# 168 of 832 gathered tiles picked by TensorE masks, as one stream that begins in the softmax

## The chip, the cores and the metric

One core of a Trainium2 chip. The metric is the device time of one execution in microseconds. The kernel before takes 7449.73 us (median of 3 runs, 7446.31 to 7466.89).

## What is computed

Two blocks of a graph network over 3125 nodes of 64 values and 103,125 edges, sorted by destination. The first is a relational layer: a row of a table of node and relation products is fetched per edge, multiplied by the edge's weight, and summed by destination. The second has five attention layers (two heads) one behind the other:

```python
edge_emb = (edge_attr_full @ eW.T + eb).reshape(-1, HEADS, C)
xt = x @ W
x_j = xt[src_f].reshape(-1, HEADS, C) + edge_emb
x_i = xt[dst_f].reshape(-1, HEADS, C)
alpha = (jnp.concatenate([x_i, x_j], axis=-1) * att[None]).sum(-1)
alpha = jax.nn.leaky_relu(alpha, NEG_SLOPE)
amax = jax.ops.segment_max(alpha, dst_f, num_segments=N)[dst_f]
ex = jnp.exp(alpha - amax)
denom = jax.ops.segment_sum(ex, dst_f, num_segments=N)[dst_f] + 1e-16
out = jax.ops.segment_sum(x_j * (ex / denom)[..., None], dst_f, num_segments=N)
return out.mean(axis=1) + b
```

Both blocks sit behind a layer norm and a relu and are added to their input; a relu stands between the attention layers.

## The kernel before

**Tiles.** Edges lie in slots: 832 tiles of 128 slots, 8 tiles to a group (G), 104 groups, four passes (NIT) of 26 groups (TURN). Nodes are 25 blocks (NB) of 128. Each tile belongs to one block of destinations, so that summing a tile is one product of its 128x128 one-hot of destinations with the tile's 128 weighted rows, added up in PSUM at the tile's block (`add_tile`, line 905).

**Stages.** A preparation sorts edges into slots (61 to 1220 us). The relations stage (1380 to 2371 us) goes through all 104 groups once: POOL gathers a row of table 0 for each slot (line 569, `area`), DVE multiplies by the edge weights (L1401) and builds what the later layers read back from DRAM: one-hots of the source's low 7 bits (L1381, 16-bit), of its block (L1382), of the destination (L1389), and masks (L1413). Then come five attention layers of about 1010 us. In each: node products and table 1 into DRAM; the hots stage, where PE multiplies source scores by the loaded low one-hots (L1046) and DVE picks by the block's one-hot and sums (L1489, L1495); the softmax, a chain of scans over 104 rows on DVE with five small transposes on PE for the carries (L1057, L1059), with sums in `run_total` in SBUF, then reciprocals (L1550), and transposes of the weights and loops back to slots (L1064, L1071); ten matmuls that zero the accumulators (L1077); and the accumulate loop.

**The accumulate loop.** For each group POOL gathers 7 of 8 tiles from table 1 (`ring`, one indirect DMA for a tile, 182 a pass, 728 a layer). The last tile of a group is fetched by PE (`PE_TILES`): 25 matmuls of a mask (128 sources of one block against 128 slots) with the 16-bit parts of the node rows (L946), 3 that turn the result (L953), and a product with the layer's weights (L958), with a copy by ACT behind each; ACT's last copy puts the rows into the ring (L1787). Three masks are in SBUF at a time, reloaded by ACT as they come free, and by SP at the start of each pass (`load_masks`). DVE weights the rows (L1593, L1597), PE scatters them (L905), two groups behind at most. In `add_up` PE's order is written out: a pick, the turn of the tile before, four tiles scattered, its weights, four more.

**POOL and its gates.** The ring holds one pass. POOL gathers on, and at groups 0, 2, 4, 8 and 13 of a pass it waits until DVE has staged the indices of a group of the pass before (`GATES`, lines 535 and 566), which DVE does behind its last read of that group's rows (L1603 in the loop, L1405 in the relations stage). Group 13 of a pass waits for group 25, the last, of the pass before.

```python
GATES = {0: 1, 2: 3, 4: 7, 8: 12, 13: TURN - 1}
PE_TILES = [(G - 1,) for _ in range(TURN)]
```

## Time and profile before

| | |
|---|---|
| median of 3 runs | 7449.73 us |
| the profiled execution | 7454.63 us |
| its span | 7452.8 us |
| PE busy | 4856.8 us, 65% |
| DVE busy | 4308.4 us, 58% |
| POOL busy | 5370.7 us, 72% |
| ACT busy | 560.5 us, 8% |
| mean granted TensorE clock | 0.722 of full |
| chain that ended last | POOL 53%, issue 21%, PE 13%, DVE 7%, DMA 5% |

Busy time leaves out an engine's issue of DMAs, so that POOL, which does little but issue gathers, is full at about three quarters; the chain has it with the issue time beside it. Shares over the whole span mix stages with different limits, and the rows further down are taken stage by stage. Times in a timeline are microseconds from the start of the span.

### The profile page before, as it was taken

The numbers are of one execution on the slowest core, as the hardware profiler recorded it, in microseconds if no ns is written. First come the engines' busy times: TensorE is split into PE (matmuls) and PEld (weight loads), VectorE is DVE, ScalarE is ACT, GpSimd is POOL, SyncE is SP. The second block draws the span as 40 slices with busy tenths as digits, with TensorE's granted clock in tenths as the row PEclk, the third lists the DMA queues.
The fourth block names the chain that finished last, engine by engine and source line by source line (L and its number), as shares of the span: only waits on it lengthen the run. The fifth ranks groups of instructions, "written<-read, shape, count | busy, mean of one in ns | idle before, by whom it ended". The sixth has DMA issues, their size and how long they took to land.

```text
span 7452.8 us, 142117 instructions
## 1 busy us (share of the span) xinstructions
PE 4856.8 (65%) x44667; PEld 4257.9 (57%) x44668; DVE 4308.4 (58%) x12259; ACT 560.5 (8%) x1797; POOL 5370.7 (72%) x5654
## 2 busy tenths in 40 slices
PE   4655555354444479776498764897765977639876
PEld 3544444344443468665487654786654866538866
DVE  8555554777766765335764338653367643485533
ACT  0000000000000011010011010110000110101100
POOL 0777775777776777776777767777767777677776
PEclk9555555555555789786698767897777987669987
DMA  4222224466665767556586546775575765558754
GB/s 85 64 70 71 70 70 123 142 206 199 186 187 173 235 196 236 163 170 182 158 248 204 166 123 213 216 237 165 154 226 148 241 189 169 146 172 245 228 166 129
DMA packets 839651, 1261.87 MB, mean 169 GB/s; under 512 B 382726, under 2 KB 493856, under 8 KB 837807
## 3 DMA queue, kind: packets, MB, share of 16 engines
q1 hardware_dynamic: 513878, 615.06, 27.4%
q0 software_dynamic: 172896, 274.67, 15.5%
q10 hardware_dynamic: 152385, 365.80, 14.4%
q8 instruction: 282, 4.62, 0.3%
q14 instruction: 210, 1.72, 0.1%
HBM read 1079.08 MB, written 175.91 MB: 168 GB/s over the span
## 4 chain that ended last, share of the span: by engine, by line
POOL 53%; issue 21%; PE 13%; DVE 7%; DMA 5%; SPq 1%; ACT 0%; DVEq 0%; POOLq 0%; ACTq 0%
POOL ring L569 32%; POOL slots L539 11%; POOL area L569 10%; PE ps L905 4%; PE ps L946 3%; DMA hi_hot_n<-hihot_dram 3%; PE ps L1011 1%; PE ps L1046 1%; DVE sj_part L1495 1%; DVE picked_n L1489 1%; DVE run_total L1550 1%; PE ps L958 1%; PE ps L1032 1%; DMA fill_dram<-empty_fill 1%; PE ps L953 0%
## 5 line engine op out<-in xcount | busy, mean ns | idle before, releaser
L569 POOL DMA_INDIRECT ring<-tab,idx_stage x3640 | 3587.4, 986 | 1095.0 <-issue 1091.8
L905 PE MATMUL ps<-sums_in,onehot 128*128 128x100 f32 x8320 | 1357.9, 314 | 556.7 <-DVE sums_in L1597 556.5
L905 PEld LDWEIGHTS ps<-sums_in,onehot 128*128 128x128 f32 x8320 | 1171.9, 218 | 686.9 <-issue 605.4
L1593 DVE TENSOR_TENSOR ps<-ring,ps 128x256 f32<-128x256 f32 (+2 forms) x1560 | 531.6, 341 | 1681.3 <-DMA ring<-tab,idx_stage 1099.1
L946 PE MATMUL ps<-h_parts,mask_in_sb 128*128 128x192 bf16 x13000 | 1287.2, 262 | 0.0
L946 PEld LDWEIGHTS ps<-h_parts,mask_in_sb 128*128 128x128 fp8e4 x13000 | 1170.1, 105 | 18.2 <-issue 1.6
L569 POOL DMA_INDIRECT area<-tab,idx_stage x832 | 800.6, 962 | 250.7 <-issue 249.1
L539 POOL DMA_INDIRECT slots<-payload,pos x806 | 800.4, 993 | 235.0 <-issue 223.3
L1046 PE MATMUL ps<-s_src,lo_hot_n 128*128 128x50 bf16 x12480 | 422.8, 195 | 274.3 <-DMA hi_hot_n<-hihot_dram 258.6
L1046 PEld LDWEIGHTS ps<-s_src,lo_hot_n 128*128 128x128 bf16 x12480 | 397.5, 103 | 299.5 <-issue 185.6
L905 PE MATMUL ps<-area 128*128 128x64 f32 x1664 | 380.8, 423 | 277.9 <-DVE area L1401 277.9
L905 PEld LDWEIGHTS ps<-area 128*128 128x128 f32 x1664 | 361.8, 329 | 299.7 <-issue 299.7
L1593 DVE TENSOR_TENSOR weighted<-ring,ps 128x256 f32<-128x256 f32 (+2 forms) x1560 | 505.0, 324 | 0.0
L863 PE MATMUL ps<-nothing 128*128 128x1 bf16 x827 | 150.1, 181 | 526.7 <-DVE ea_turned L1377 237.0
L863 PEld LDWEIGHTS ps<-nothing 128*128 128x128 bf16 x827 | 105.0, 127 | 645.9 <-DVE ea_turned L1377 267.6
L1597 DVE TENSOR_TENSOR sums_in<-ps,weighted 128x256 f32<-128x256 f32 x1040 | 441.1, 424 | 35.7
L1413 DVE TENSOR_SCALAR mask_sb<-src_in_sb,iota_blk 128x256 fp8e4<-128x256 uint16 x1300 | 408.3, 389 | 0.0
L813 PE MATMUL ps<-snap,lo_hotT 128*128 128x25 f32 x1650 | 366.7, 389 | 2.0
L813 PEld LDWEIGHTS ps<-snap,lo_hotT 128*128 128x128 f32 x1650 | 357.6, 331 | 8.4
L535 POOL TENSOR_TENSOR gate<-gate 128x1 int32<-128x1 int32 x234 | 54.3, 232 | 418.7 <-DVE pos L1237 182.5
L1489 DVE TENSOR_TENSOR picked_n<-ps,hi_hot_n 128x400 f32<-128x400 f32 x520 | 270.6, 568 | 129.2 <-PE ps L1046 94.7
L1773 ACT CAST src_parts<-ps 128x192 bf16<-128x192 f32 x520 | 165.4, 318 | 1822.0 <-PE ps L946 1819.6
(298 smaller groups left out, 5266.0 us busy)
## 6 DMA issues: line engine op xcount, KB each, us to landing
onehot<-onehot_dram SPq DMA_DIRECT2D x520, 512.0 KB
mask_in_sb<-mask_dram ACTq DMA_DIRECT2D x460, 400.0 KB
lo_hot_n<-lohot_dram SPq DMA_DIRECT2D x260, 512.0 KB
ring<-tab,idx_stage POOLq DMA_INDIRECT x3640
onehot_dram<-area ACTq DMA_DIRECT2D x104, 512.0 KB
row_in<-rows_dram SPq DMA_DIRECT2D x75, 704.0 KB
mask_dram<-mask_sb ACTq DMA_DIRECT2D x52, 800.0 KB, 3.9
ea_in_sb<-ea_dram SPq DMA_DIRECT2D x624, 64.0 KB
```

Of the source, the lines that this page charges most:

```text
L539: pool.indirect_dma_start(slots, bass.IndirectOffsetOnAxis(ap=pos[0:rows, q, k:k + 1], axis=0), payload[0:rows, q, k * W_PAY:(k + 1) * W_P ...
L569: pool.indirect_dma_start(ring_rows[:, starts[j] + u, :], None, table, bass.IndirectOffsetOnAxis(ap=idx_stage[:, t:t + 1], axis=0),).then_ ...
L813: mm = nc.tensor.matmul(bank(3 + q, TE, NB, k * NB), lo_hotT[:, q, k, :], snap[:, q, k, :], start=True, stop=True)
L863: nc.tensor.matmul(bank(b, P, 1, BANK - 1), nothing16[:], nothing16[:, 0:1], start=True, stop=True)
L905: return nc.tensor.matmul(ps[:].rearrange("p k c -> p (k c)")[:, bass.ds(off, sums_in.shape[1])], onehot, sums_in, start=False, stop=True, ...
L946: mm = nc.tensor.matmul(pe_rows(k), mask_in_sb[:, k % MASKS, b, :], h_parts[:, :, b, :], start=(b == 0), stop=(b == NB - 1))
L1046: mm = nc.tensor.matmul(bank(4 + q % LH, P, HEADS * NB, u * HEADS * NB), lo_hot_n[:, q, u * P:(u + 1) * P], s_src3[:, k, :, :].rearrange(" ...
L1413: last = V.tensor_scalar(mask_sb[:, c, :, b, :], src_in_sb[:, c, :, :], iota_blk[:, b:b + 1], None, ALU.is_equal, saturate=False)
L1489: V.tensor_tensor(sj_picked[:, q % LH, :, :, :], bank(4 + q % LH, P, G * HEADS * NB).rearrange("p (u h b) -> p u h b", u=G, h=HEADS), hi_h ...
L1593: order.step(V.tensor_tensor(place, rows[:, :, head * D:(head + 1) * D], weights_ps[:, head, u0:u1].unsqueeze(2).to_broadcast([P, u1 - u0, ...
L1597: last = V.tensor_tensor(sums_in[:, q, half * (G // 2):(half + 1) * (G // 2), 0:D], first_head, weighted[:, half], ALU.add)
L1773: nc.scalar.copy(src_parts[:, k % 2, :], pe_rows(k)).then_inc(rows_split, 1)
```

## The change

It does six things.

1. 16 of the 26 groups of a pass have two tiles fetched by PE (tiles 3 and 7), the others one: 42 a pass, 168 a layer. POOL gathers 166 a pass, 664 a layer. Picked tiles have 42 places in the ring. The gates stay.
2. The picks are one stream over the passes, 21 tiles ahead of the scatter. The first 21 of a layer are issued between the transposes of the softmax (`LEAD_PARTS`), the loop of each pass then picks 42, the last pass, written out behind the loop, 21. Masks are loaded ahead once a layer; ACT places a tile in `place_tile`.
3. The low one-hots are 8 bits wide, in DRAM and SBUF.
4. The softmax's running sums are in PSUM (`running`, four banks); the last products are made per head.
5. The space for masks comes from the residual, which goes to DRAM (`x_dram`) and comes back at the end. Table 1 is stored in seven batches.
6. Masks are built one by one as 16-bit values and packed to 8 bits by ACT; in the relations stage each of 26 groups builds one or two (`MASKS_AT`).

The core of the diff, with the constants:

```diff
-PE_TILES = [(G - 1,) for _ in range(TURN)]
+PE_TILES = [(G // 2 - 1, G - 1) if j * 16 % 26 < 16 else (G - 1,) for j in range(TURN)]
 PE_TURN = sum(len(us) for us in PE_TILES)
 PE_AT = [sum(len(us) for us in PE_TILES[:j]) for j in range(TURN + 1)]
 PE_GROUP = [j for j in range(TURN) for _ in PE_TILES[j]]
-PE_RING = 3
+PE_RING = PE_TURN
+NPE = NIT * PE_TURN
+LEAD_PARTS = (1, 5, 2, 6, 2, 3, 2)
+LEAD = sum(LEAD_PARTS)
+EXP_AT = sum(LEAD_PARTS[:3]) + 2
 MASKS = 3
```

The picks on PE:

```diff
+            def pick_tile(l, i, k, follows):
+
+                pick(l, i, k, 0, 8)
+                if follows:
+                    turn_picked(l, i, k - 1)
+                pick(l, i, k, 8, 16)
+                if follows:
+                    apply_weights(l, i, k - 1)
+                pick(l, i, k, 16, NB)
+
...
+                for n in range(tiles):
+                    pick_tile(l, i, LEAD + n, n > 0)
+                    scatter((n + 1) * (TURN * G) // PE_TURN - G // 2)
+                turn_picked(l, i, LEAD + tiles - 1)
+                scatter(tiles * (TURN * G) // PE_TURN)
+                apply_weights(l, i, LEAD + tiles - 1)
                 scatter(TURN * G)
...
                 for r in range(5):
+                    pick_ahead(LEAD_PARTS[r])
                     pe.wait_ge(carry_cols, l * 5 + r + 3)
                     nc.tensor.transpose(bank(7, P, P), carry_col[:], ident[:]).then_inc(carry_turned, 1)
                     pe.wait_ge(carry_rows, l * 5 + r + 1)
                     nc.tensor.transpose(bank(7, P, P, P), carry_row[:], ident[:]).then_inc(carry_back, 1)
 
                 for h in range(HEADS):
+                    pick_ahead(LEAD_PARTS[5 + h])
+                    if h == 1:
+                        turn_picked(l, 0, LEAD - 1)
                     arrived(weights_ready, l * HEADS + h + 1, 2 * h)
                     for u in range(G):
                         mm = nc.tensor.transpose(bank(2 * h + u // 4, P, NG, (u % 4) * NG), scores[:, h, u * P:(u + 1) * P],
                                                  ident[0:NG, 0:NG])
...
-                    add_up(l, i)
+                with pe.Fori(0, NIT - 1) as i:
+                    add_up(l, i, PE_TURN)
+                add_up(l, NIT - 1, PE_TURN - LEAD)
 
 
```

The gathers on POOL, the loads of one-hots on SP, and table 1:

```diff
-                    for u in range(tiles[j]):
+                    for n, u in enumerate(tiles[j]):
                         t = j * G + u
                         pool.indirect_dma_start(
...
                         ).then_inc(gathered[j], 16)
 
             pool.wait_ge(tab0_out, 16 * (NB + 1))
             with order.loop(NIT, len(GATES)) as i:
-                gather(tab0_rows, ring0, i, [G] * TURN, range(0, TURN * G, G))
...
                             fill_dram, bass.IndirectOffsetOnAxis(ap=start_row[:, b:b + 1], axis=0),
                             node_terms[:, b, :], None).then_inc(fill_out, 16)
-                arrived(tab1_out, l * 16 + 16)
+                arrived(tab1_out, l * (16 * SB) + 16 * SB)
                 with order.loop(NIT, len(GATES)) as i:
-                    gather(tab1, ring_rows, (l + 1) * NIT + i, POOL_N, POOL_AT)
+                    gather(tab1, ring_rows, (l + 1) * NIT + i, POOL_TILES, POOL_AT)
...
                         pair = slice(2 * q, 2 * q + 2)
-                        sp.dma_start(lo_hot_n[:, pair, :],
+                        sp.dma_start(lo_hot_n[:, pair, :].bitcast(F32),
                                      lohot_dram[bass.ds(i * LB + 2 * q, 2)].rearrange("g p s -> p g s")
...
+            def store_rows(l, n):
+
+                b0, nb = NODE_BATCHES[n]
+                act.wait_ge(node_copied, l * HALVES + min(2 * n + 2, HALVES))
+                act.dma_start(tab1[b0 * P:(b0 + nb) * P].rearrange("(b p) c -> p b c", p=P), xt_rows[:, b0:b0 + nb]
+                              ).then_inc(tab1_out, 16)
```

The relations stage on DVE and the packing on ACT:

```diff
-                    order.step(V.tensor_scalar(lo_hot0[:, q, :], lo_in_sb[:, q, :], iota_col[:, 0:1], None, ALU.is_equal))
+                    order.settle()
+                    order.step(V.memset(gate8[:], 0.0))
+                    order.step(V.tensor_scalar(lo_hot0[:, q, :], lo_in_sb[:, q, :], iota_col[:, 0:1], None, ALU.is_equal,
+                                               saturate=False))
                     V.tensor_tensor(hi_hot0[:, q, :].rearrange("p (u b) -> p u b", u=G),
...
-
-                        dve.wait_ge(src_in[c], i * (PAIRS[c] * 32) + (j // 4 + 1) * 32)
-                        dve.wait_ge(masks_out[c], i * (PAIRS[c] * 16) + (j // 4) * 16 + 16)
-                        V.memset(gate2[:], 0.0)
+                    for k in MASKS_AT[j]:
+                        dve.wait_ge(src_in[k % 2], i * (8 * PE_TURN) + k // 2 * 16 + 16)
+                        dve.wait_ge(masks_packed, i * PE_TURN + k + 1)
                         for b in range(NB):
-                            last = V.tensor_scalar(mask_sb[:, c, :, b, :], src_in_sb[:, c, :, :], iota_blk[:, b:b + 1], None,
-                                                   ALU.is_equal, saturate=False)
+                            last = V.tensor_scalar(mask_wide[:, k % 2, b, :], src_in_sb[:, k % 2, :], iota_blk[:, b:b + 1], None,
+                                                   ALU.is_equal)
                         last.then_inc(masks_made, 1)
             V.memset(gate2[:], 0.0).then_inc(dve_stage, 1)
...
                     act.dma_start(onehot_dram[bass.ds(i * TURN + j, 1)].rearrange("o p s -> (o p) s"),
                                   onehot0[:, j % 2].rearrange("p u e -> p (u e)")).then_inc(onehot_out[j % 2], 16)
-                    if j % 2 == 0:
-                        c = j // 2 % 2
-                        act.wait_ge(masks_made, i * (TURN // 2) + j // 2 + 3)
-                        act.dma_start(mask_dram[bass.ds(i * PE_TURN + PE_AT[j], 2)].rearrange("k p c -> p k c"),
-                                      mask_sb[:, c].rearrange("p k b e -> p k (b e)").bitcast(F32)).then_inc(masks_out[c], 16)
+                    for k in MASKS_AT[j]:
+                        act.wait_ge(masks_out[k % 2], i * (8 * PE_TURN) + k // 2 * 16 + 16)
+                        act.wait_ge(masks_made, i * PE_TURN + k + 3)
+                        nc.scalar.copy(gate_act[:, 1:2], gate_act[:, 0:1])
+                        nc.scalar.copy(mask_sb[:, k % 2], mask_wide[:, k % 2], saturate=False).then_inc(masks_packed, 1)
+                        act.wait_ge(masks_packed, i * PE_TURN + k + 3)
+                        act.dma_start(mask_dram[bass.ds(i * PE_TURN + k, 1)].rearrange("o p c -> (o p) c"),
+                                      mask_sb[:, k % 2].rearrange("p b e -> p (b e)").bitcast(F32)).then_inc(masks_out[k % 2], 16)
```

The softmax:

```diff
-        scores, running, total = scores_all[:], run_total[:, 0], run_total[:, 1]
+        scores, total = scores_all[:], total_all[:]
+        running = ps[0:NG, 0:2 * HEADS, :].rearrange("p (h k) c -> p h (k c)", h=HEADS)
+        masks_sb = (x_masks[:, 0], x_masks[:, 1], last_mask[:])
...
                     order.link(V.tensor_scalar(running[:, h, :], total[:, h, :], 1e-16, None, ALU.add))
                     order.link(V.reciprocal(running[:, h, :], running[:, h, :]))
+                    last = V.tensor_tensor(loops[:, h, :], loops[:, h, :], running[:, h, :], ALU.mult)
+                    if h == 1:
+                        last.then_inc(loops_ready, 1)
                     V.tensor_tensor(scores[:, h, :], scores[:, h, :], running[:, h, :],
                                     ALU.mult).then_inc(weights_ready, 1)
-                V.tensor_tensor(loops, loops, running, ALU.mult).then_inc(loops_ready, 1)
```

Placing the tiles on ACT:

```diff
+            def place_tile(l, i, k):
+
+                first = l * NPE + i * PE_TURN
+                act.wait_ge(masks_used, l * MASK_STEPS + MASKS + i * PE_TURN + k + 1)
+                nc.scalar.copy(src_parts[:, k % 2, :], pe_rows(k)).then_inc(rows_split, 1)
+                if not isinstance(i, int) or i * PE_TURN + k + MASKS < NPE:
+                    act.dma_start(masks_sb[k % MASKS].rearrange("p b e -> p (b e)").bitcast(F32),
+                                  mask_dram[bass.ds(i * PE_TURN + k + MASKS, 1)].rearrange("o p c -> (o p) c")
+                                  ).then_inc(masks_in[k % MASKS], 16)
+                act.wait_ge(rows_turned, first + k + 1)
+                nc.scalar.copy(src_rowsT[:, k % 2, :], pe_rowsT(k)).then_inc(rows_copied, 1)
+                act.wait_ge(xt_made, first + k + 1)
+                turn, n = divmod(k, PE_TURN)
+                if not isinstance(i, int) or i > 0:
+                    act.wait_ge(sums_ready, ((l + 1) * NIT + i + turn - 1) * TURN + PE_GROUP[n] + 1)
+                nc.scalar.copy(ring_rows[:, POOL_AT[TURN] + n, :], pe_xt(k)).then_inc(xt_placed, 1)
...
                 act.dma_start(filled[0:NG].rearrange("g s c -> g (s c)"),
                               fill_dram[0:SL].rearrange("(g s) c -> g (s c)", g=NG)).then_inc(fill_in, 16)
+                for k in range(EXP_AT):
+                    place_tile(l, 0, k)
                 arrived(shifted, l + 1)
                 nc.scalar.activation(scores, scores, ACT.Exp)
                 loops = filled[0:NG, :, HEADS:]
                 nc.scalar.activation(loops, loops, ACT.Exp).then_inc(exp_done, 1)
...
                 for h in range(HEADS):
                     act.wait_ge(loops_turned, l * HEADS + h + 1)
                     nc.scalar.copy(loop_vals[:, h, :].rearrange("p (k c) -> p k c", k=2),
                                    ps[:, 4 + 2 * h:6 + 2 * h, 0:NT // 2]).then_inc(loops_copied, 1)
```

**DVE in the relations stage**, behind a group's sums, where `mask_sb` (before) or `mask_wide` (after) is the mask, and each name with x25 is one piece for each block of nodes. Before, in every second group:

```order
L1405 COPY idx_stage<-idx 128x8
L1409 ISA
L1410 ISA
L1411 MEMSET gate 128x1
L1413 TENSOR_SCALAR mask_sb<-src_in_sb,iota_blk 128x2x128 x25
L1376 REGISTER_ALU
L1377 COPY ea_turned<-ps 128x128
```

After, in a group that has two masks:

```order
L1452 TENSOR_TENSOR area<-area,ps 128x512
L1456 ISA
L1456 COPY idx_stage<-idx 128x8
L1459 REGISTER_ALU
L1461 TENSOR_SCALAR mask_wide<-src_in_sb,iota_blk 128x128 x25
L1458 REGISTER_ALU
L1459 REGISTER_ALU
L1461 TENSOR_SCALAR mask_wide<-src_in_sb,iota_blk 128x128 x25
```

A run of 25 pieces made two masks at once, in 8 bits, in half of the groups; now a run makes one, in 16 bits, and there are one or two runs in every group.

**PE in the softmax**, around the second pair of carry transposes. Before, the pairs stand alone:

```order
L1059 MATMUL ps<-ident,carry_row 128x128
L1056 REGISTER_ALU
L1057 MATMUL ps<-ident,carry_col 128x128
L1058 REGISTER_ALU
L1059 MATMUL ps<-ident,carry_row 128x128
```

After, the second pair has picks ahead of it and behind it (L941 picks with the masks in `x_masks` or `last_mask`, L950 turns, L877 is the product with nothing that stands at a wait):

```order
L941 MATMUL ps<-h_parts,last_mask 128x192 x9
L1099 REGISTER_ALU
L1100 MATMUL ps<-ident,carry_col 128x128
L1101 REGISTER_ALU
L1102 MATMUL ps<-ident,carry_row 128x128
L937 REGISTER_ALU
L876 REGISTER_ALU
L877 MATMUL ps<-nothing 128x1
L941 MATMUL ps<-h_parts,x_masks 128x192 x8
L950 MATMUL ps<-ident,src_parts 64x128 x3
L941 MATMUL ps<-h_parts,x_masks 128x192 x8
```

The transposes that DVE waits for stand in PE's order behind six picks by then, the product with nothing at each marking a wait for masks.

## Rows read from the trace of the kernel before

**Rows 1.** Windows: us, busy by engine, granted clock, DMA share, GB/s
```profile
1380.00:2371.00 991.00, 476.09 (x2066) 424.18 (x2064) 726.61 (x2185) 0.00 (x0) 749.63 (x803) 0.50 0.63 194
3445.00:3585.00 140.00, 88.14 (x2496) 83.16 (x2496) 107.17 (x156) 0.92 (x1) 106.39 (x117) 0.77 0.98 301
3585.00:3687.00 102.00, 21.61 (x77) 13.58 (x78) 83.95 (x70) 5.59 (x6) 84.32 (x59) 0.53 0.21 57
3687.00:3816.00 129.00, 126.15 (x1206) 113.81 (x1205) 80.95 (x331) 21.77 (x78) 98.01 (x108) 1.00 0.83 245
```

**Rows 2.** Groups by line, POOL, behind the last gate of pass 1, layer 2
```profile
L569 POOL DMA_INDIRECT ring<-tab,idx_stage x455 | 429.5, 944 | 137.3 <-issue 137.3
```

**Rows 3.** Timeline of POOL, layer 2: start, us, what, idle before
```profile
3815.98 0.19 POOL L535 TENSOR_TENSOR gate<-gate 128x1 int32<-128x1 int32 x1 [0.42 <-DVE idx_stage L1603]
...
4384.26 0.94 POOL L569 DMA_INDIRECT ring<-tab,idx_stage  x1 [0.30 <-issue]
```

**Rows 4.** Timeline of PE in pass 0, and at the start of pass 1
```profile
3698.24 2.22 PE L946 MATMUL ps<-h_parts,mask_in_sb 128*128 128x192 bf16 x25
3700.40 0.35 PE L953 MATMUL ps<-ident,src_parts 128*64 128x128 bf16 x3
3700.68 1.14 PE L905 MATMUL ps<-sums_in,onehot 128*128 128x100 f32 x8
3701.75 0.48 PE L958 MATMUL ps<-w_now,src_rowsT 64*128 64x128 f32 x2
3702.16 1.14 PE L905 MATMUL ps<-sums_in,onehot 128*128 128x100 f32 x8
3703.13 0.17 PE L863 MATMUL ps<-nothing 128*128 128x1 bf16 x1
...
3821.78 3.81 PE L946 MATMUL ps<-h_parts,mask_in_sb 128*128 128x192 bf16 x25
```

**Rows 5.** Groups by line in the relations stage
```profile
L569 POOL DMA_INDIRECT area<-tab,idx_stage x786 | 746.0, 949 | 237.0 <-issue 235.5 <-DVE idx_stage L1405 1.2
L1413 DVE TENSOR_SCALAR mask_sb<-src_in_sb,iota_blk 128x256 fp8e4<-128x256 uint16 x1300 | 408.3, 389 | 0.0
...
L1377 DVE COPY ea_turned<-ps 128x128 f32<-128x128 f32 x104 | 29.5, 284 | 206.3 <-PE ps L890 195.8 <-issue 10.4
```

**Rows 6.** Timeline of DVE in the relations stage (the same start in three windows, short to long)
```profile
1505.78 0.48 DVE L1381 TENSOR_SCALAR lo_hot<-lo_in_sb,iota_col 128x1024 bf16<-128x1024 bf16 x1
1506.17 0.36 DVE L1382 TENSOR_TENSOR hi_hot<-ps,src_hi 128x200 bf16<-128x200 f32 x1
...
1508.95 0.33 DVE L1413 TENSOR_SCALAR mask_sb<-src_in_sb,iota_blk 128x256 fp8e4<-128x256 uint16 x1
...
1508.95 0.86 DVE L1413 TENSOR_SCALAR mask_sb<-src_in_sb,iota_blk 128x256 fp8e4<-128x256 uint16 x3
...
1508.95 7.55 DVE L1413 TENSOR_SCALAR mask_sb<-src_in_sb,iota_blk 128x256 fp8e4<-128x256 uint16 x24
```

**Rows 7.** Timeline of DVE at the kernel's start
```profile
7.01 0.17 DVE L1119 TENSOR_SCALAR ident<-iota_row,iota_col 128x128 f32<-128x128 f32 x1
7.10 0.28 DVE L1120 TENSOR_SCALAR ident<-iota_row,iota_col 128x128 bf16<-128x128 f32 x1
7.30 0.28 DVE L1121 TENSOR_SCALAR before<-iota_row,iota_col 128x128 f32<-128x128 f32 x1
```

**Rows 8.** Groups by line in the hots stage of layer 2
```profile
L1046 PE MATMUL ps<-s_src,lo_hot_n 128*128 128x50 bf16 x2496 | 88.1, 198 | 54.3 <-DMA hi_hot_n<-hihot_dram 50.4 <-DVE picked_n L1489 3.6
```

**Rows 9.** Timeline of PE at the end of the softmax of layer 2
```profile
3679.99 6.99 PE L1077 MATMUL ps<-zeros 128*128 128x500 f32 x10
...
3686.84 0.33 PE L946 MATMUL ps<-h_parts,mask_in_sb 128*128 128x192 bf16 x2
```

**Rows 10.** Timeline of DVE, softmax of layer 2
```profile
3655.15 0.69 DVE L1549 TENSOR_SCALAR run_total<-run_total 104x1024 f32<-104x1024 f32 x1
...
3662.47 1.23 DVE L1551 TENSOR_TENSOR scores_all<-scores_all,run_total 104x1024 f32<-104x1024 f32 x1
```

183 lines of the change are left out of this document (92 added, 91 removed).

## The prediction

> **What bounds the kernel now.** I read the windows first, one stretch per stage, then the groups of instructions with what ended their idle time, then the timelines of the engines that a window shows nearly full. The stretches in rows 1 are the relations stage and, of the second of five alike layers, the picking of scores by one-hots (the hots stage), the softmax, and the first pass of the accumulate loop. The reader is to see in each which engine or transfer has no room. In the relations stage POOL is busy 750 of 991 us, yet its 786 gathers stand behind one another with only issue time between them: 746.0 us busy and 235.5 us of issue [rows 5], 1.25 us from one to the next. So POOL sets that stage, and DVE, busy 727 us, waits. In the hots stage the DMA engines are busy 0.98 of the time [rows 1] and PE waits for the one-hots 50.4 us [rows 8]. The softmax is a chain on DVE. Pass 0 of the loop is PE's (126 of 129 us busy), and from then on it is POOL: 455 gathers, 429.5 us busy and 137.3 us of issue, 1.25 us each [rows 2]. The point that matters most is where these two meet: POOL runs ahead in its ring, and at the last gate of pass 1 (that of group 13, which waits for DVE to stage group 25 of pass 0) it has arrived just in time: 0.42 us of wait at 3815.98 [rows 3]. After that gate it gathers without a pause until 4385.20 [rows 3].
>
> **The loop, per layer.** POOL issues 664 gathers where it issued 728: 64 x 1.25 = 80 us less. It would all be won if POOL had no gate. But the gate at group 13 of pass 1 now comes later. On PE a picked tile costs 2.16 (25 mask matmuls) + 0.28 (turn) + 0.41 (weights) + 0.03 = 2.88 us, and eight scattered tiles (1.07 + 0.97), 0.255 each [rows 4]. Pass 0 is now 26 x 2.88 + 208 x 0.255 = 128 us, and the trace has 3815.98 - 3686.84 = 129.1 [rows 3, 9]; the price holds. After the change the same pass on PE is 42 x 2.88 + 208 x 0.255 = 174 us, since the stream goes on with pass 1's tiles while pass 0 is scattered. DVE stages group 25 when group 23 is scattered, some 6 us ahead of PE's end: 168 us. Then POOL has 83 gathers of pass 1 and 2 x 166 left, 415 x 1.25 = 519 us, before 455 x 1.25 = 569. From the first pick counted to the last gather: 168 + 519 = 687 against 129 + 569 = 698, so **-11 us per layer**, not -80. PE's whole loop, 147 x 2.88 + 832 x 0.255 = 636 us, stays under 687, so PE is not the last bound behind that gate. DVE has two short instructions more in groups with two tiles, hidden while a group takes POOL at least 6 x 1.25 us. PE no longer stops at the end of a pass for masks; that was hidden behind POOL already.
>
> **Ahead of the loop, per layer.** (a) Hots stage: low one-hots in 8 bits take 512 KB to 256 KB per pair of groups, 13.6 MB of the 42 MB that 301 GB/s x 140 us makes [rows 1], so DMA needs 95 us. DVE is next: busy 107 us [rows 1], with the jumps of its loop some 120: **-19**. (b) The first pick of the loop waits for the softmax. 21 picks are issued between its transposes. PE is busy 21.6 of 102 us there [rows 1]; 21 picks take 60 us at full clock, and at half each is 1.6 longer (3.81 against 2.22 for 25 matmuls [rows 4]). I take the delays as a half-finished pick ahead of some transposes: +1.9, +1.3 and some 1.3 more, **+4.5**. Below, nothing (PE always through); above, rival C. (c) The running sums in PSUM: the two additions of 0.69 us [rows 10] I put at 1.22 there, what the product of as many elements beside them takes [rows 10], and half a microsecond for the rest (bounds: nothing, and twice this): **+1.5**. (d) Ten zero matmuls, 6.99 us [rows 9], run at full clock behind so many picks: **-3**. Together -16. POOL's own start, earlier by up to 4 us, since table 1 is stored in batches, is hidden behind the gate. With the loop: **-27 per layer, -136 over five**; I hold anything from -45 to -180 for possible.
>
> **The relations stage.** Here masks are built for later. Before: 52 pairs x 25 pieces of 2x128 elements, 8-bit out. After: 168 masks x 25 pieces of 128, 16-bit out, packed by ACT. The trace has no such piece, so the price comes from three rows of the same operation with a column operand. 128 elements: 7.10 to 7.30, 0.20 us [rows 7]. 256: one takes 0.33 to its end and three 0.86, so one follows another after (0.86 - 0.33) / 2 = 0.26 [rows 6]. 1024 in 16 bits both ways: 1505.78 to 1506.17, 0.39 [rows 6]. The first two differ by 0.065 for 128 elements, 0.5 ns each; so 0.13 us is fixed. 0.39 - 0.13 over 1024 is 0.26 ns each, double that rate. A 128-element 16-bit piece is 0.13 + 0.033 = **0.162 us**. Ends: 0.09 (what passed between 7.01 and 7.10, for the first of them) and 0.196 (no gain by 16 bits). I take 0.162, which both kinds of row give. In all 4200 x 0.162 = 680 us against 1300 x 0.262 = 341.
>
> Beside gathers it is more: 24 pieces take 7.55 us, (7.55 - 0.33) / 23 = 0.314 each, where the first three come at 0.26 [rows 6]. That is a sixth of the time lost; for 168 masks in 104 groups, 25 x 0.162 x 1.615 = 6.54, over 0.84 gives 7.8 us; I keep 7.7. A group without its masks is (726.6 - 408.3) / 104 = 3.06 us of work [rows 1, 5]; the 8-bit one-hot of 1024 elements adds 0.27, a memset and its drain 0.1, mask starts 0.1. So DVE has **11.2 us per group**, POOL 8 x 991 / 786 = 10.1. DVE takes the stage over: 104 x 11.18 = 1163, some 12 for loop jumps, 1175 against 991: **+184**. The waits that DVE has now, 206.3 us for the turned features [rows 5], are within that: each group has a mask after its sums, and PE turns the next features behind it, in 4 us. ACT, which packs them, does nothing now in this stage (busy 0.00 [rows 1]) and would have to take over 6 us a mask to hold it up. The break-even of the whole change is a piece of 0.149 us.
>
> The Trainium skill, page "VectorE: DVE Perf Modes", section "The TRN2 errata — SBUF-src ops pay a fixed extra latency per instruction", has 58 + elements/rate cycles at 0.96 GHz; for the piece that is an estimate of 94 ns, and 127 ns for the 128-element row. By it DVE would stay under POOL, and the sum would lose its +184. This case's row, 0.20 us, is half again as long as the rule makes it, so here the row is taken.
>
> **At nothing:** the residual's trip to DRAM (issued by ACT in the relations stage, 0.8 MB, back while the last layer ends; uncovered some 5 us once); masks loaded as one stream (DMA is busy 0.83 in pass 0 [rows 1], with 1.6 times the masks but a pass 1.35 times as long about 0.8); table 1 in seven stores; the products split per head.
>
> **Sum.** 7454.6 (the profiled execution, span 7452.8) - 136 + 184 = 7502; the median of the runs is 5 below it, so **7497**.
>
> **Rivals.**
> A, faster: mask pieces cost near 0.10 us, and the relations stage stays POOL's. Its mechanism: what is fixed in rows 7 and 6 is a wait for the column operand that streams of equal instructions overlap. It decides below 0.149. For it: the first of the three equal ones gives way to the next after 0.09 us [rows 7]. Against: the second takes 0.20, and 25 equal pieces in a row pay it in rows 6. Time: 7450 - 136 = 7314. By the rule of the Trainium skill's page named above it would come out on this side too.
> B: the gate at group 13 doesn't hold POOL, and the loop gains its 80 us: 7450 + 184 - 5 x (80 + 4) = 7214, the 4 being POOL's earlier start. Against: POOL arrives at it on the microsecond now, and PE's pass grows.
> C: PE at half clock in the softmax. It was 0.53 there with PE busy 21.6 of 102 us [rows 1]. If 21 picks don't raise it, each costs some 1.6 us more, 21 x 1.6 = 34 us per layer on the chain: 7497 + 170 = 7667. For it: picks come in bunches with waits between.
> D: 16-bit masks come at 0.5 ns an element, 0.196 us a piece: group 12.7 us, 7497 + 155 = 7652. Against: the 1024-element row, of the same operation, with bf16 in; here the input is uint16.
> The change does less than it says where DVE or PE, not POOL, holds a stretch; that is the forecast itself.
>
> **How the numbers follow.** Forecast 0.58 (its own range 7430 to 7560), A 0.16, B 0.04, C 0.09, D 0.13. What a measurement of this kernel tells from no change is 0.3%, 7427 to 7472. Faster: A, B and 0.04 of the forecast, 0.24. Same: 0.14, the forecast's low end. Slower: 0.62. The range 7300 to 7620 holds A and most of the forecast, and leaves out B, C and half of D.
>
> **What would show it.** In the changed profile: mean spacing of the mask pieces (0.16 right, 0.10 A, 0.20 D); POOL waiting for DVE's staged groups in the relations stage, which ends near 2555; a hots stage of about 120 us with DMA clearly below 0.98; POOL idle at the last gate of pass 1 for DVE, some 40 us, and at no other for long; the granted clock in the softmax near 1, with the chain 5 us longer, not 34. The prediction is wrong if the relations stage ends where it did, or if layers shorten by more than 40 us.

## The result, and the profile after

The changed kernel takes **7406.40 us** (median of 5 runs, 7401.79 to 7409.16) where the one before takes 7449.73: a ratio of 0.9938 (95% interval 0.9924 to 0.9953), 43 us or 0.6% faster. The forecast was 7497, slower; the time lies in its range, on the other side of no change. The profiled execution took 7409.16 us, its span is 7407.5.

From the page of the profile after, busy time by engine, and the chain that ended last:

```profile
PE 5540.9 (75%) x54847; PEld 4777.2 (64%) x54848; DVE 4650.4 (63%) x15857; ACT 1327.1 (18%) x3093; POOL 5016.0 (68%) x5334
...
POOL 34%; DVE 21%; issue 20%; PE 19%; DMA 4%; DVEq 1%; ACT 0%; SPq 0%; POOLq 0%; ACTq 0%
```

POOL's share of the chain has fallen from 53% to 34%, DVE's has risen from 7% to 21% and PE's from 13% to 19%. Where the time went is read stage by stage. The table has, in microseconds, the mean over the five layers (first row: once); the borders are starts of instructions in both traces: of DVE's first one-hot of low bits (L1381 before, L1431 after) for the relations stage, of the multiply by block one-hots (L1489, L1537) for the hots stage, of the zero matmuls (L1077, L1124), and of the copies that stage a group's indices (L1603, L1651) for groups 25 and 103.

| stretch | before | after | difference |
|---|---|---|---|
| start of the relations stage to the first hots stage | 1045.9 | 1099.8 | +54 |
| hots stage | 132.1 | 125.1 | -7.0 |
| softmax, to the first zero matmul | 97.9 | 103.7 | +5.8 |
| zero matmuls | 6.1 | 5.9 | -0.2 |
| last zero matmul to group 25 staged | 129.2 | 167.2 | +38.0 |
| from there to group 103 staged | 580.3 | 525.1 | -55.2 |
| from there to the next hots stage, or the end | 59.6 | 58.6 | -1.0 |

Five layers: 5 x (-19.8) = -99. With the relations stage +54: -45, which is the difference of the two spans, 7407.5 - 7452.8. The windows of the profile after that answer to [rows 1], in the same columns (relations stage, hots stage, softmax and pass 0 of layer 2):

```profile
1380.00:2424.00 1044.00, 479.88 (x2079) 427.94 (x2079) 1036.65 (x5114) 490.15 (x334) 768.24 (x803) 0.50 0.63 198
3474.00:3600.00 126.00, 82.26 (x2518) 78.47 (x2514) 105.47 (x155) 0.73 (x1) 95.96 (x105) 0.83 0.81 219
3600.00:3708.00 108.00, 88.34 (x727) 69.53 (x728) 89.07 (x87) 23.14 (x69) 73.72 (x62) 0.86 0.47 139
3708.00:3876.00 168.00, 167.75 (x1671) 146.19 (x1670) 79.91 (x349) 34.02 (x121) 79.98 (x89) 1.00 0.69 220
```

In the relations stage DVE is busy 1037 of 1044 us: it has taken the stage over. POOL doesn't wait for it, which the forecast had named as a sign: it gathers from 1310.6 to 2385.6 us without a wait at a gate, and DVE ends behind it. DMA is down to 0.81 in the hots stage, PE is at 0.86 of full clock in the softmax instead of 0.53, and pass 0 is PE's still, at full clock, but 168 us long. The groups that answer to [rows 5]:

```profile
L583 POOL DMA_INDIRECT area<-tab,idx_stage x786 | 765.5, 974 | 237.3 <-issue 237.2
L1461 DVE TENSOR_SCALAR mask_wide<-src_in_sb,iota_blk 128x128 bf16<-128x128 uint16 x4179 | 706.6, 285 | 0.0
...
L1425 DVE COPY ea_turned<-ps 128x128 f32<-128x128 f32 x103 | 28.9, 281 | 3.5 <-issue 3.5
```

and the timeline of DVE there, a group with two masks and one with one:

```profile
1502.41 8.41 DVE L1461 TENSOR_SCALAR mask_wide<-src_in_sb,iota_blk 128x128 bf16<-128x128 uint16 x50
...
1514.03 4.20 DVE L1461 TENSOR_SCALAR mask_wide<-src_in_sb,iota_blk 128x128 bf16<-128x128 uint16 x25
```

50 pieces end after 8.41 us; a lone one lasts 0.24, so they follow at (8.41 - 0.24) / 49 = 0.167 us (0.24 by the same view cut to one piece). Behind POOL's last gather, at 2385.6, 50 pieces stand as follows:

```profile
2408.01 8.22 DVE L1461 TENSOR_SCALAR mask_wide<-src_in_sb,iota_blk 128x128 bf16<-128x128 uint16 x50
```

That is (8.22 - 0.24) / 49 = 0.163 each without gathers. The forecast of 0.162 for a piece was right, and the sixth that it added for POOL's gathers isn't there. DVE no longer waits for the turned features (3.5 us of idle against 206.3). POOL at the last gate of pass 1, in layer 2, and what it does from there on, for [rows 3] and [rows 2]:

```profile
3874.70 0.19 POOL L549 TENSOR_TENSOR gate<-gate 128x1 int32<-128x1 int32 x1 [46.48 <-DVE idx_stage L1651]
```

```profile
L583 POOL DMA_INDIRECT ring<-tab,idx_stage x415 | 391.8, 944 | 125.1 <-issue 125.0
```

46.48 us of wait where there were 0.42, and then 415 gathers in 391.8 + 125.1 us. It isn't the only wait, as the forecast had it: at the four gates ahead of this one POOL waits 17.4, 2.8, 8.8 and 1.9 us in layer 2.

### The profile page after: what moved, and what is told of

The parts are those of the page before. It is cut to its first block, busy times and chain, and to the rows that moved or that the text cites. A ratio compares the mean times of both kernels' runs of the same rounds, so it can differ in the third digit from the quotient of the medians.

```text
span 7407.5 us, 169604 instructions
## 1 busy us (share of the span) xinstructions
PE 5540.9 (75%) x54847; PEld 4777.2 (64%) x54848; DVE 4650.4 (63%) x15857; ACT 1327.1 (18%) x3093; POOL 5016.0 (68%) x5334
## 4 chain that ended last, share of the span: by engine, by line
POOL 34%; DVE 21%; issue 20%; PE 19%; DMA 4%; DVEq 1%; ACT 0%; SPq 0%; POOLq 0%; ACTq 0%
POOL ring L583 23%; POOL slots L553 11%; DVE mask_wide L1461 9%; PE ps L941 8%; PE ps L919 4%; DVE sj_part L1543 2%; DVE picked_n L1537 2%; PE ps L957 1%; PE ps L1044 1%; DMA hi_hot_n<-hihot_dram 1%; PE ps L950 1%; DVE ps L1598 1%; DMA onehot<-onehot_dram 1%; PE ps L1065 1%; PE ps L1079 1%
## 5 line engine op out<-in xcount | busy, mean ns | idle before, releaser
L583 POOL DMA_INDIRECT ring<-tab,idx_stage x3320 | 3219.5, 970 | 1004.4 <-issue 1002.4
L941 PE MATMUL ps<-h_parts,x_masks 128*128 128x192 bf16 x14000 | 1464.3, 251 | 0.0
L1626 DVE TENSOR_TENSOR sums_in<-ea_in_sb,ps 128x256 f32<-128x256 f32 x520 | 219.9, 423 | 1582.5 <-PE ps L919 1230.9
L941 PEld LDWEIGHTS ps<-h_parts,x_masks 128*128 128x128 fp8e4 x14000 | 1108.3, 99 | 121.3 <-issue 5.3
L877 PE MATMUL ps<-nothing 128*128 128x1 bf16 x1407 | 245.8, 175 | 734.1 <-DVE ea_turned L1425 315.3
L941 PE MATMUL ps<-h_parts,last_mask 128*128 128x192 bf16 x7000 | 724.5, 248 | 0.0
L877 PEld LDWEIGHTS ps<-nothing 128*128 128x128 bf16 x1407 | 161.9, 115 | 867.3 <-DVE ea_turned L1425 345.9
L1461 DVE TENSOR_SCALAR mask_wide<-src_in_sb,iota_blk 128x128 bf16<-128x128 uint16 x4200 | 710.1, 284 | 0.0
L1641 DVE TENSOR_TENSOR ps<-ring,ps 128x192 f32<-128x192 f32 (+2 forms) x1880 | 585.5, 311 | 120.0 <-DMA ring<-tab,idx_stage 101.9
L941 PEld LDWEIGHTS ps<-h_parts,last_mask 128*128 128x128 fp8e4 x7000 | 540.5, 98 | 60.5 <-issue 1.2
L1641 DVE TENSOR_TENSOR weighted<-ring,ps 128x192 f32<-128x192 f32 (+2 forms) x1880 | 552.5, 294 | 0.0
L1755 ACT CAST mask_sb<-mask_wide 128x3200 fp8e4<-128x3200 bf16 x168 | 479.3, 2853 | 0.0
## 6 DMA issues: line engine op xcount, KB each, us to landing
row_in<-rows_dram SPq DMA_DIRECT2D x75, 704.0 KB
```

The source lines that it names most:

```text
L583: pool.indirect_dma_start(ring_rows[:, starts[j] + n, :], None, table, bass.IndirectOffsetOnAxis(ap=idx_stage[:, t:t + 1], axis=0),).then_ ...
L877: nc.tensor.matmul(bank(b, P, 1, BANK - 1), nothing16[:], nothing16[:, 0:1], start=True, stop=True)
L941: mm = nc.tensor.matmul(pe_rows(k), masks_sb[k % MASKS][:, b, :], h_parts[:, :, b, :], start=(b == 0), stop=(b == NB - 1), skip_group_chec ...
L1461: last = V.tensor_scalar(mask_wide[:, k % 2, b, :], src_in_sb[:, k % 2, :], iota_blk[:, b:b + 1], None, ALU.is_equal)
L1626: V.tensor_tensor(edge_sums[:, :, :, 0:EF], ea_in_sb[:, q, :].rearrange("p (t f) -> p t f", t=G).unsqueeze(2) .to_broadcast([P, G, HEADS, ...
L1641: order.step(V.tensor_tensor(place, rows[:, :, head * D:(head + 1) * D], weights_ps[:, head, u0:u1].unsqueeze(2).to_broadcast([P, u1 - u0, ...
```

## The experiments

In each the changed kernel or the one before is edited for one purpose; of longer edits the core is shown. "Layer" is the mean over five, by the borders of the table. Times are medians; the kernel before, run beside them, had medians of 7448.8 to 7450.0.

**1. More gates.** In the changed kernel:

```diff
-GATES = {0: 1, 2: 3, 4: 7, 8: 12, 13: TURN - 1}
+GATES = {0: 1, 2: 3, 4: 7, 8: 12, 13: 16, 17: 20, 21: TURN - 1}
```

> The changed kernel with two more gates on POOL: group 13 of a pass waits for group 16 of the pass before (not 25), 17 for 20, 21 for 25. Theory (POOL is held at group 13 until PE has done pass 0): its one wait of 47 us per layer goes or falls under 10 us, and PE becomes the bound: three passes of 181 us and a last one of 21 picks, some 113, so that the loop takes about 664 us from the last zero matmul where it took 692: 28 us per layer, 140 in all, 7266 us. Rival (the last gathers are held by the DMA queues or by DVE, and only wait elsewhere): the 47 us show up behind other waits, within 20 us of 7406. The relations stage stays at 1044 us in both.

Measured: **7298.75 us**, 0.9799 of the kernel before (0.9785 to 0.9812), 108 us less than the changed kernel. POOL's waits for staged groups in the loop of layer 2 (in all, times, longest), of the changed kernel and of this one:

```profile
POOL gate L549 <- DVE idx_stage L1651: 77.4, 5, 46.5
```

```profile
POOL gate L549 <- DVE idx_stage L1651: 32.7, 4, 18.1
```

Both windows begin at the last zero matmul. The wait of 46.5 us is gone and those at the early gates have stayed. The loop takes 167.7 + 505.5 = 673 us, 19 less than 692, where 664 was expected; a layer is 19.6 us shorter by the borders of the table, 98 in all, and of the few microseconds that are left most lie in the preparation, which the edit doesn't touch. The windows of passes 1, 2 and 3 show why:

```profile
3875.00:4056.00 181.00, 173.75 (x1699) 151.22 (x1697) 84.95 (x370) 34.99 (x124) 137.77 (x151) 0.98 0.75 232
4056.00:4237.00 181.00, 179.24 (x1774) 155.63 (x1772) 87.25 (x380) 36.60 (x130) 137.77 (x151) 1.00 0.77 239
4237.00:4370.00 133.00, 109.24 (x955) 95.45 (x955) 83.80 (x346) 16.86 (x58) 67.12 (x73) 0.93 0.61 188
```

Passes 1 and 2 are PE's, 174 and 179 us busy of 181. In the last one, 21 picks long, PE is done with picks half-way; in the rest it waits 12.4 us for DVE's sums and 5.0 for loads of one-hots. POOL no longer ends the loop: in layer 2 its last gather ends 32 us ahead of the staging of group 103 (4325.2 and 4357.3), where in the changed kernel it was 5.6 us (4394.1 and 4399.7). The gate held the loop, and PE stands right behind it.

**2. 8-bit one-hots alone**, in the kernel before (building, storing, loading; one wait of PE for two groups):

```diff
-            lo_hot0 = sb("lo_hot0", [P, 2, GS], BF16, zero)
+            lo_hot0 = sb("lo_hot0", [P, 2, GS], FP8, zero)
...
-                lo_hot_n = sb("lo_hot_n", [P, LB, GS], BF16, stage)
+                lo_hot_n = sb("lo_hot_n", [P, LB, GS], FP8, stage)
```

> The kernel before with 8-bit low one-hots alone (building, storing, loading, and PE's wait ahead of them for a pair of groups). Theory (before the change POOL is busy without a pause from the first gather of a layer to its last, so that nothing ahead of the loop counts): the hots stage falls from 132 to 125 us, POOL's spans of 940 us per layer stay, and the time is within 10 us of 7450; the relations stage stays at 991. Rival (the stages ahead of the loop add up, as the prediction had it): 7 us off each of five layers, about 7415.

Measured: **7459.49 us**, 1.0013 (1.0004 to 1.0022). The hots stage of layer 2, in a window with the columns of the others:

```profile
3444.00:3570.00 126.00, 80.73 (x2450) 77.06 (x2450) 100.59 (x150) 3.05 (x2) 96.21 (x105) 0.80 0.81 215
```

DMA is at 0.81 as in the changed kernel, and the stage falls from 132.1 to 123.9 us. But from group 25 to 103 the loop takes 588.3 instead of 580.3: all 8 us are given back. POOL gathers from its first tile of table 1 to its last, 941 to 942.5 us per layer where it took 940.4 to 940.6 before, and starts no earlier (3444.57 and 3444.64 in layer 2). Why the run is 10 us slower than the kernel before is open.

**3. 30 picked tiles a pass.** In the changed kernel:

```diff
-PE_TILES = [(G // 2 - 1, G - 1) if j * 16 % 26 < 16 else (G - 1,) for j in range(TURN)]
+PE_TILES = [(G // 2 - 1, G - 1) if j * 4 % 26 < 4 else (G - 1,) for j in range(TURN)]
```

> The changed kernel with two tiles of a group picked in 4 groups of a pass, not 16: 30 picked tiles a pass, 120 in all. Theory (gate at group 13): pass 0 ends 34 us earlier but POOL has 30 gathers more behind the gate (445 x 1.25 = 556), so the loop keeps about 690 us; the relations stage has 8.3 us of DVE per group, under POOL's 10.1, and goes back to 991: 7406 - 53 = about 7350. Rival (each tile taken off POOL wins 1.25 us): 48 gathers more per layer cost 60 us each layer, 7406 - 53 + 300 = 7650.

Measured: **7414.25 us**, 0.9953 (0.9938 to 0.9968): 8 us more than the changed kernel, not 56 less and not 244 more. The relations stage to the first hots stage is 36 us shorter than in the changed kernel, where 53 were expected. DVE has slack there again:

```profile
1378.00:2383.00 1005.00, 475.45 (x2062) 423.69 (x2060) 839.68 (x3885) 348.17 (x236) 763.21 (x802) 0.50 0.60 185
```

What is missing lies with POOL, whose gathers set the stage again: from 1380 us on they stand 1.275 us apart, start to start, beside the new mask pieces, and 1.256 in the kernel before, so that 832 of them take 15 us more.

In a layer group 25 is staged at 140.7 us (134 was expected; DVE leads by less when fewer picks stand between), and from there it is 562.2, the 445 gathers of 1.25 us and 6 behind them. The loop is 11 us longer than with 42 tiles, so the theory holds in kind: 48 gathers more per layer cost 11 us, not 60.

**4. Masks in 8 bits**, in the changed kernel: the same 128-element pieces, at the lower rate, with a memset on DVE ahead of each mask.

```diff
-            mask_wide = sb("mask_wide", [P, 2, NB, P], BF16, zero)
+            mask_wide = sb("mask_wide", [P, 2, NB, P], FP8, zero)
```

> The changed kernel with the mask pieces written in 8 bits (128 elements still), ACT copying 8 bits to 8, and one memset on DVE ahead of each mask. Both theories: without gathers beside it a piece takes 0.196 us instead of 0.163. Theory A (the loss of a sixth beside POOL's gathers, which the changed kernel doesn't show, belongs to 8-bit output): about 0.23 a piece, a group 3.3 + 1.615 x 25 x 0.23 = 12.7 us, the relations stage 1330 us, 7690 in all. Theory B (it belongs to the length of the piece of 256): about 0.20, a group 11.5, the stage 1205 us, 7565 in all.

Measured: 7529.37 us (one run). DVE's timeline, 25 pieces of one mask, and POOL's gathers in the stage:

```profile
1498.58 5.13 DVE L1463 TENSOR_SCALAR mask_wide<-src_in_sb,iota_blk 128x128 fp8e4<-128x128 uint16 x25
...
L584 POOL DMA_INDIRECT area<-tab,idx_stage x786 | 776.1, 987 | 237.1 <-issue 236.0 <-DVE idx_stage L1457 0.6
```

(5.13 - 0.28) / 24 = 0.20 us a piece, 0.28 being what one lasts. That is theory B: 8-bit output alone loses next to nothing to gathers (0.196 a piece behind POOL's last gather). The stage is 136 us longer than in the changed kernel, 168 x 25 x (0.199 - 0.166) = 139 by the means over all pieces beside gathers. The theory's 7565 was 36 us too high all the same.

**5. More gates and 36 tiles.** The gates of the first run and `j * 10 % 26 < 10`.

> The changed kernel with the three-gate version of the end of a pass (13 waits for 16, 17 for 20, 21 for 25) and 10 of 26 groups with two picked tiles: 36 a pass, 144 in all. If what the first runs say holds (relations stage: DVE's group of 3.3 us and 4.15 per mask against POOL's gathers; layers: PE's 2.88 us per picked tile in every pass against POOL's 1.25 per gather from its first one on), the relations stage has 3.3 + 1.385 x 4.15 = 9.05 us per group and is POOL's again, near 995 us (45 less than the changed kernel); in a layer PE's passes take some 165 us and POOL, with 688 gathers of 1.25 and some 40 us of early gate waits, ends some 663 us behind the zero matmuls, so that the loop stays at 665 to 675. About 7240. If instead picks are what pays, 24 fewer of them per layer cost 30 us each layer, about 7410.

Measured: **7214.51 us**, 0.9684 (0.9670 to 0.9697): 235 us under the kernel before and 192 under the changed one. The relations stage to the first hots stage is 1069.9 us (1099.8), 30 us less and not the 45 expected: POOL's gathers stand 1.281 us apart there, as in the changed kernel, and not 1.256. A layer is 953 us in the mean, 33 less than in the changed kernel, with group 25 staged at 154.6 and 506.9 us behind it. POOL's waits from its first gather of layer 2 to its last:

```profile
POOL gate L549 <- DVE node_terms L1515: 29.4, 4, 26.9
POOL gate L549 <- DVE idx_stage L1651: 17.2, 3, 10.1
```

Apart from the fills at the layer's start it waits 17.2 us, and its last gather ends 5 us ahead of the staging of group 103 in each layer (4296.5 and 4301.6 in layer 2): POOL ends the loop again, with little idle time.

**6. More gates in the kernel before**, the edit of the first run.

> The kernel before with the two more gates alone. Theory (there POOL never waits at group 13, 0.42 us at most): no gain, within 10 us of 7450, the loop stays at 704 to 717 us from the last zero matmul. Rival (finer gates free something besides the wait of pass 0, so that their 107 us in the changed kernel don't speak for PE's pass): 20 us or more off.

Measured: **7456.61 us**, 1.0011 (1.0002 to 1.0020); from group 25 to 103 it is 581.5 us (580.3). With 26 picks a pass the gate costs nothing; the 108 us of the first run come from the changed kernel's longer pass 0.

**7. Three tiles ahead instead of 21**, in the changed kernel:

```diff
-LEAD_PARTS = (1, 5, 2, 6, 2, 3, 2)
+LEAD_PARTS = (1, 1, 0, 1, 0, 0, 0)
 LEAD = sum(LEAD_PARTS)
-EXP_AT = sum(LEAD_PARTS[:3]) + 2
+EXP_AT = sum(LEAD_PARTS[:3])
```

> The changed kernel with 3 tiles picked ahead in the softmax instead of 21 (gates as in the changed kernel). Theory (group 13's gate): the softmax gets back 3 to 5 us of its 5.8; pass 0 still has 42 picks and 208 scatters and ends at 167 to 172; PE's last pass has 39 picks and 165 us instead of 113, so PE ends at 695 and no longer behind POOL's 692: within 10 us of 7406 in all. Rival (the picks in the softmax are the gain of the change): the 18 tiles move into the loop and cost 52 us per layer, about 7660.

Measured: **7469.39 us**, 1.0026 (1.0017 to 1.0036), 63 us more than the changed kernel: neither. Windows of the softmax and of the last pass of layer 2:

```profile
3600.00:3710.00 110.00, 30.45 (x302) 24.31 (x298) 92.95 (x78) 7.16 (x13) 81.26 (x69) 0.60 0.26 76
4250.00:4435.00 185.00, 176.91 (x1739) 154.06 (x1737) 91.49 (x389) 35.89 (x128) 116.50 (x125) 1.00 0.70 218
```

The last pass has 39 picks, PE is busy 177 of 185 us, and the loop ends at 708 us instead of 692: it is PE's now, 13 us later than I had it, since passes 1 and 2 take 181 to 187 us where 42 picks and 208 scatters make 174. 4 to 6 us of that are PE idle at the start of a pass, where the profile shows nothing that it waits for. That is 16 us per layer, about what the run costs.

The softmax gets nothing back (103.4 against 103.7), by two changes that nearly cancel. Ahead of the additions of [rows 10] it is 1.7 us shorter in the mean; a pick still stands ahead of the first carry transpose, with 1.90 us of wait in layer 2. Behind them it is 1.3 us longer: PE's clock is at 0.60 in the softmax, not 0.86, and the eight transposes of the second head's weights, in layer 2 of the changed kernel and of this one, are

```profile
3697.25 0.91 PE L1110 MATMUL ps<-ident,scores_all 104*128 104x104 f32 x8
```

```profile
3704.30 1.63 PE L1110 MATMUL ps<-ident,scores_all 104*128 104x104 f32 x8
```

**8. Pieces of one mask**, in the kernel before:

```diff
-                            last = V.tensor_scalar(mask_sb[:, c, :, b, :], src_in_sb[:, c, :, :], iota_blk[:, b:b + 1], None,
-                                                   ALU.is_equal, saturate=False)
+                            for g in range(2):
+                                last = V.tensor_scalar(mask_sb[:, c, g, b, :], src_in_sb[:, c, g, :], iota_blk[:, b:b + 1],
+                                                       None, ALU.is_equal, saturate=False)
```

> The kernel before with each mask piece of 2x128 elements written as two of 128 (8 bits still): 2600 pieces. The question is where the 0.05 us a piece goes that the kernel before loses beside gathers. Theory (the form of the piece, two masks in one): the pieces stand 0.198 apart on average as in the fourth run, hardly above the 0.196 without gathers, DVE has 4.95 us per group for them and stays under POOL: the relations stage at 991 us. Rival (something else of the kernel before, such as its DMAs or ACT's idleness): a late piece of 0.4 us once per gather, a mean of 0.23.

Measured: 7518.7 us (one run). DVE's timeline:

```profile
1499.43 0.29 DVE L1377 COPY ea_turned<-ps 128x128 f32<-128x128 f32 x1 [3.97 <-PE ps L890]
...
1502.75 9.91 DVE L1414 TENSOR_SCALAR mask_sb<-src_in_sb,iota_blk 128x128 fp8e4<-128x128 uint16 x49
```

(9.91 - 0.28) / 48 = 0.20 us a piece: as expected no loss of the kind of [rows 6]. But the relations stage is 61 us longer, which I had not seen: in groups without masks DVE waits 3.97 us for PE's turned features, so two groups are 13.15 + 7.08 = 20.2 us of DVE's time, 1050 for 52 pairs. From the first group staged to the last the stage has 1049 us where it had 988.

**9. Two masks side by side**, in the kernel before, so that 256 elements are one run:

```diff
-            mask_sb = sb("mask_sb", [P, 2, 2, NB, P], FP8, zero)
+            mask_sb = sb("mask_sb", [P, 2, NB, 2 * P], FP8, zero)
```

> The kernel before with the two masks of a pair side by side in SBUF, so that a piece is 256 elements in one run and not 2 times 128 (the store to DRAM sorts them out, in runs of 128 bytes). Theory A (the length of 256 in 8 bits loses to gathers): spacing 0.26 and 0.46 once per gather as in the kernel before, mean 0.31. Theory B (the stride between the two masks, 3200 bytes, loses): mean under 0.27. The time may rise by the store's small runs; only the pieces are looked at.

Measured: 7458.8 us (one run). 24 pieces in DVE's timeline:

```profile
1507.36 7.52 DVE L1413 TENSOR_SCALAR mask_sb<-src_in_sb,iota_blk 128x256 fp8e4<-128x256 uint16 x24
```

(7.52 - 0.33) / 23 = 0.313, as before: theory A. What loses is the piece of 256 elements, whatever its layout; whether its length or its 0.26 us decides, no run separates.

**10. Picks placed otherwise**, on top of the fifth run: `LEAD_PARTS = (0, 6, 1, 6, 1, 3, 1)`.

> The version with 36 tiles and the two more gates, and the picks in the softmax placed as 0, 6, 1, 6, 1, 3, 1 (18 tiles) instead of 1, 5, 2, 6, 2, 3, 2. The first, third and fourth carry transposes stood 2.0, 1.8 and 1.2 us behind picks in the changed kernel. Theory: some 4 us less per layer ahead of the zero matmuls. If POOL, which runs from its first gather, ends the layer (it waits under 20 us in the loop of the fifth run), no more than the gate waits shrink: within 10 us of 7215. If PE's passes end it, 20 us less, 7195.

Measured: **7221.71 us**, 0.9697 (0.9684 to 0.9710), 7 us more than the fifth. The softmax did not get shorter (104.9 against 103.6). DVE's waits at the five carries did, from 6.5 to 4.2 us in the mean, but two others grew. ACT comes later to its exponential, behind the picked tiles that it places; layer 2 has DVE ready at 3578.30 and the exponential at 3579.26:

```profile
3578.30 0.06 DVE L1583 MEMSET gate<- 128x1 f32 x1
3579.26 1.91 ACT L1837 ACTIVATE scores_all<-scores_all 104x2048 f32<-104x2048 f32 x1
...
3583.09 3.80 DVE L1586 TENSOR_TENSOR ps<-filled,scores_all 104x2048 f32<-104x2048 f32 x1 [4.73 <-ACT filled L1839]
```

That wait is 5.4 us in the mean and 4.0 in the fifth run. And behind the additions 1.8 us are lost, with the eight transposes of the second head's weights at 1.63 us in layer 2 where the fifth run has 0.91. The time is within the 10 us of 7215 that were expected if POOL ends the layer, and POOL does (its last gather ends 5 us ahead of group 103's staging); but as nothing was saved ahead of the loop, the time alone doesn't tell.

## Why the prediction was wrong, point by point

**The step that failed: the relations stage, "a sixth of the time lost".** It gave +184; measured +54. The piece was right (0.162 forecast, 0.167 with gathers beside it). I had carried the loss that 256-element pieces have beside gathers over to pieces of half the length, in proportion to time. Runs 4, 8 and 9 show that it belongs to the 256-element piece: of 8 bits or 16, pieces of 128 elements lose next to nothing, and a side-by-side 256 loses as before. Without it the same sum is 6.54 + 3.06 + 0.47 = 10.07 us per group, 1047 us and 12 for loop jumps, 68 more than 991; the forecast would have been 7381, faster. The sign hung on this one term. Its wider reading was right: DVE took the stage over from POOL, and the stage costs over half of what the layers win. But the comparison beside it, DVE's time per group against POOL's 10.1, was not: POOL begins some 70 us ahead of DVE (1311.0 and 1380.4 in the kernel before), so that DVE has 991 us for its 104 groups and sets the stage from 9.5 us a group on.

**Loop: -11 forecast, -17 measured.** The half about the change held: group 25 staged 168 us after the picks begin (167.2 behind the zero matmuls), a wait of "some 40 us" at that gate (46.5), 415 gathers in 519 (516.9), and run 1 removes the wait and wins 19 us a layer, up to where PE holds the loop. What was off is the value before. I read it in layer 2, where POOL reached the gate as it opened; in the other four the loops took 705.6 to 717.5 us, against 704.0 there; the mean is 709.5. In layer 2 alone, which the forecast had read, the loop is 12 us shorter (692.1 against 704.0). Runs 2 and 6 show the same from the other side: before, nothing held POOL from its first gather on.

**Hots stage: -19 forecast, -7 measured.** A size: I took 140 us from a window drawn around layer 2, its edges with it; by the same borders that layer had 135.5, the slowest of five, and came down to 123.5, a floor of 124 and not 120. And the step stands on a condition that the text didn't state: run 2 shows that in the kernel before these microseconds are worth nothing, since POOL sets the layer from its first gather. They count in the changed kernel because its loop is tied to PE's first pass, which begins when the softmax ends: behind the last zero matmul it takes 691.7 to 693.1 us in all five layers, whatever came ahead.

**Softmax: +4.5 and +1.5 forecast, +5.8 measured.** The sum was right, its terms less so. DVE's timeline in the softmax of layer 2, at the carries and at the addition of [rows 10] (the kernel before has 0.43 to 0.58 us of wait at each carry):

```profile
3607.45 0.35 DVE L1488 TENSOR_TENSOR_SCAN carry_row<-row_flags,ps 2x103 f32<-2x103 f32 x1 [2.46 <-issue]
...
3638.80 0.35 DVE L1484 TENSOR_TENSOR_SCAN carry_row<-row_flags,ps 2x103 f32<-2x103 f32 x1 [2.36 <-issue]
...
3662.92 0.35 DVE L1488 TENSOR_TENSOR_SCAN carry_row<-row_flags,ps 2x103 f32<-2x103 f32 x1 [1.80 <-issue]
...
3675.24 1.23 DVE L1597 TENSOR_SCALAR ps<-total_all 104x1024 f32<-104x1024 f32 x1
```

2.46, 2.36 and 1.80 us where 0.43, 0.57 and 0.58 stood, 5.0 us of picks ahead of transposes; and 1.23 for 0.69 in PSUM, twice. But layer 2 has the longest softmax of the five. In the mean the waits at the carries grow from 2.8 to 6.2 us, 3.4 and not 4.5; the additions cost 1.1; and 1.3 come behind them, 1.0 of it between DVE's last copy and the zero matmuls, for which the forecast had half a microsecond. Run 7 agrees with the first part: with 3 picks 1.7 us come back ahead of the additions.

**Zero matmuls: -3 forecast, -0.2 measured.** In layer 2 they take 5.99 us for 6.99 [rows 9]. Windows of the five microseconds ahead of them and of their own six, layer 2:

```profile
3697.00:3702.00 5.00, 3.56 (x29) 3.09 (x29) 2.11 (x3) 1.96 (x4) 0.00 (x0) 0.98 0.48 157
3702.00:3708.00 6.00, 5.93 (x13) 2.65 (x14) 5.08 (x22) 0.01 (x1) 0.00 (x0) 0.73 0.94 294
```

The granted clock is 0.98 ahead of them and 0.73 in them: it fell again while they ran, behind a stretch in which PE was busy 3.56 of 5 us. In layers 1 and 5 it was down to 0.56 and 0.50 already in the five microseconds ahead, and they took 7.34 and 6.93 us, as before (6.62 and 7.14).

**The rivals.** A (7314) did not hold: the piece costs 0.163 and not 0.10, and the stage did not stay POOL's, though it cost 54 us and not 184. By the rule of the Trainium skill, page "VectorE: DVE Perf Modes", section "The TRN2 errata — SBUF-src ops pay a fixed extra latency per instruction", the piece is 94 ns by estimate; the trace has 163, and the trace decides. B: the gate holds POOL, and without it (run 1) the loop gains 19 more and not 69, since PE is behind it. C: PE's clock did rise with the picks, 0.53 to 0.86. D: 16-bit input of whole numbers goes at the higher rate, 0.163 and not 0.196 (run 4 has the 0.196).

The difference in parts: +54 from the relations stage, 5 x -7.0 from the hots stage, 5 x 5.8 from the softmax, 5 x -17.2 from the loop, and -6 from the rest.

## What to carry to other kernels

Work taken off the engine that bounds a loop is won only up to the next thing that engine waits for; here a gate that cost nothing with 26 picks held POOL 47 us a layer with 42, and without it the loop is 19 us shorter, up to where PE holds it. Two more entries in a table of gates were worth more (108 us) than the change itself (43), and with fewer picks, so that DVE had slack again, 235. Read a wait's slack in every repetition of the stage, not in the one that is nearest to it, and ask of every saved microsecond ahead of it whether the bounding engine was waiting then. A loss by contention that is measured on one instruction should not be scaled to another length: give both its values to the range.

## What the runs showed of the hardware

Beside POOL's gathers, TENSOR_SCALAR pieces on DVE that follow one another at 0.26 us (256 elements) lose 0.2 us about once per gather, 0.31 in the mean. Pieces at 0.163 (16-bit) and 0.196 us (8-bit) of 128 elements, as measured behind POOL's last gather, come at 0.167 and 0.20 beside gathers. It is then POOL that pays a little: the mean gather is 949 ns beside the former [rows 5], 974 beside the 16-bit pieces, 987 beside the 8-bit ones, and gathers stand 1.256, 1.281 and 1.294 us apart, start to start. The 832 gathers of the stage take 1075 us from the first to the last in the changed kernel and 1056 in the one before, which a kernel pays where POOL sets the stage (runs 3 and 5). The Trainium skill, page "SBUF — State Buffer", section "🔬 SBUF: two separate sides", has a pair of ports that DVE and GpSimd share by a lock held for the whole instruction. That one waits for the other agrees with these rows; why the side that waits changes between 0.20 and 0.26 us is open, and was not tried further.
